# Two conv blocks on one core: the order and the banks of transposes and conv1 between the groups on banks 0 to 3

## The chip, the core and the metric

The kernel runs on one core of a Trainium2 chip. The metric is the device time of one execution, in microseconds. TensorE (PE in the profile, its weight loads PEld) multiplies and transposes; ScalarE (ACT) here moves every result out of PSUM; VectorE (DVE) does the depthwise convolution; SyncE (SP) issues every DMA; GpSimd (POOL) only clears buffers at the start. PSUM, where TensorE's results land, has 8 banks, each 512 fp32 values wide on 128 partitions.

## The reference, cut to what matters

Two blocks of the same shape, one after the other, on x of 32 images, 56 x 56 pixels, 512 channels, all fp32:

```
def _L0_conv_ref(x, ...):            # layer 1: the same, with its own weights
    h = group_conv1x1(x, w1, b1)     # 512 -> 128 channels, 8 groups
    h = jax.nn.relu(bn(h, ...))
    h = channel_shuffle(h, G)
    h = bn(depthwise3x3(h, dw_w, dw_b), ...)
    h = bn(h, ...)
    h = bn(group_conv1x1(h, w2, b2), ...)   # 128 -> 512 channels
    return jax.nn.relu(x + h)
```

The batch norms use given means and variances, so they are folded into weights and biases before the first step.

## The kernel before, in words

An image is cut into 4 units of 14 rows (784 pixels, 7 tiles of 112); there are 128 units. Step `s` of a software pipeline works on several units at once, each at another stage: unit s enters, unit s-3 gets the end of layer 0, unit s-4 the first convolution of layer 1, unit s-6 the end of layer 1. A stage works in two parts, part 0 with 4 tiles (448 pixels) and part 1 with 3 tiles (336 pixels). Steps 0 to 133 exist; the steps 8 to 127 run in a hardware loop of 4 steps a turn. A step has all its stages from step 6 to step 127.

TensorE's work of a step, with the short names used from here on:

- **M0, M1** (`mid_part`, lines 293 to 315): end of layer 0 for parts 0 and 1 of unit s-3. Four accumulating groups in **banks 0 to 3**: second conv (L303), bias (L307), and x added by transposing it onto the sum (L311). M0 starts when the layer 0 results have been copied to `q_sb` (`q_moved[0]`).
- **T00, T01, T10, T11** (`transposes`, line 269): unit s of x turned to channels on partitions; the first figure is the part, the second the pair of 128-channel chunks. Each fills two banks: 8 transposes of L279 in part 0, 6 in part 1.
- **B** (`conv1(1, ...)`): first conv of layer 1 on unit s-4, parts 0 and 1, one bank each (L289 with `mid_sb`).
- **O0, O1** (`out_part`): end of layer 1 for unit s-6: bias (L326), second conv (L333) and the transposed residual (L338), again in **banks 0 to 3**. O0 also waits for the layer 1 copies to `q_sb` (`q_moved[1]`).
- **A** (`conv1(0, ...)`): first conv of layer 0 on unit s (L289 with `xt_sb`).

ScalarE empties each of these: `mid_pair` (L425) twice per M, `out_pair` (L436) twice per O, `x_pair` (L395) once per T, `h_part` (L405) once per part of A and of B, and after each layer's two `h_part` one `tap0` (L415), the first depthwise tap. Its queue is served strictly in the order in which its `step` is written. VectorE does the other 8 taps of each layer (L599), 16 a step, in the order of `TAP_ORDER`: the first tap of its step waits for the `h_part` of layer 0 of the step before, the sixth for that of layer 1.

M0, O0, M1 and O1 follow each other on the same four banks, so each waits until ScalarE has emptied the one before (`mid_ready`, `o_ready`); what TensorE does between two of them is what covers that wait. Before, TensorE's order and banks are:

```
M0 | T00(4,5) B(6,7) | O0 | T01(4,5) | M1 | T10(6,7) | O1 | T11(4,5) A(6,7) | next M0
```

SyncE's step, in queue order: load part 0 of unit s+1 (after M0), four copies of layer 0 (`move`, L209), store part 0 of unit s-6, then load part 1 (after M1), four copies of layer 1, store part 1.

Of the kernel before, what the change touches and what calls it, by code (L numbers as in the profile page):

```python
# [13 lines left out]
IMAGES, H, W, C = 32, 56, 56, 512  # L14
# [23 lines left out]
QUAD = 32  # L38
# [10 lines left out]
PLAIN, HIDDEN, TILED = 0, 1, 2  # L49
ORDERS = 3  # L50
PER = C // GROUPS

# [4 lines left out]
def conv_stack_kernel(nc, x, cols, w1, w2, masks, ident, out):  # L59
# [3 lines left out]
    with ExitStack() as ctx:  # L63
# [15 lines left out]
        w1_sb = sb("w1_sb", [P, LAYERS, CHUNKS, HID // CHUNKS])  # L79
# [81 lines left out]
        def active(s, lag):  # L161
            return not isinstance(s, int) or 0 <= s - lag < TOTAL
# [76 lines left out]
        def _(pe):  # L239
# [43 lines left out]
            def conv1(n, part, src, ready, free):  # L283
                pe.wait_ge(*ready)
                if free is not None:
                    pe.wait_ge(*free)
                a, b = span(part)
                for c in range(CHUNKS):
                    mm = pe.matmul(ps[QUAD * c:QUAD * (c + 1), 6 + part, 0:b - a], w1_sb[:, n, c, :],  # L289
                                   src[:, c, a:b], start=True, stop=True)  # L290
                mm.then_inc(c1_filled[n], 1)

# [50 lines left out]
            def step(s, u, i):  # L343


                here, mid, back, late = (active(s, lag) for lag in (0, LAG_MID, LAG_C1, LAG_OUT))
                w, v, z = s - LAG_MID, s - LAG_C1, s - LAG_OUT

                if mid:
                    if active(s, LAG_OUT + 1):  # L350
                        free = (o_ready, 4 * z)
                    else:
                        free = (mid_ready, 4 * w) if active(s, LAG_MID + 1) else None
                    mid_part(s, u, i, 0, free)
                if here:
                    transposes(s, u, i, 0, 0, 4, (xt_ready, 4 * s) if active(s, 1) else None)
                if back:
                    src = mid_sb[:, (u - LAG_C1) % UNITS, :, :]
                    free = (h_ready[0], 2 * s) if active(s, 1) else (h_ready[1], 2 * v)
                    conv1(1, 0, src, (mid_ready, 4 * v + 2), free)  # L360
                    conv1(1, 1, src, (mid_ready, 4 * v + 4), None)
                if late:
                    out_part(s, u, i, 0, (mid_ready, 4 * w + 2) if mid else (o_ready, 4 * z))
                if here:
                    transposes(s, u, i, 0, 1, 4, (xt_ready, 4 * s + 1))
                if mid:
                    mid_part(s, u, i, 1, (o_ready, 4 * z + 2) if late else (mid_ready, 4 * w + 2))
                if here:
                    if back:
                        free = (h_ready[1], 2 * v + 2)  # L370
                    else:
                        free = (h_ready[0], 2 * s) if active(s, 1) else None
                    transposes(s, u, i, 1, 0, 6, free)
                if late:
                    out_part(s, u, i, 1, (mid_ready, 4 * w + 4) if mid else (o_ready, 4 * z + 2))
                if here:
                    transposes(s, u, i, 1, 1, 4, (xt_ready, 4 * s + 2))
                    if isinstance(s, int) and s == 0:
                        prepare()
                        pe.wait_ge(bias_ready, 1)  # L380
                    conv1(0, 0, xt_sb, (xt_ready, 4 * s + 3), None)
                    conv1(0, 1, xt_sb, (xt_ready, 4 * s + 4), None)
# [4 lines left out]
        @block.scalar  # L387
        def _(act):
            def x_pair(v, part, pair, bank):
                act.wait_ge(t_filled, 4 * v + 2 * part + pair + 1)  # L390
                if not isinstance(v, int) or v > 0:

                    act.wait_ge(c1_filled[0], 2 * (v - 1) + part + 1)
                a, b = span(part)
                nc.scalar.copy(xt_sb[:, 2 * pair:2 * pair + 2, a:b], ps[:, bank:bank + 2, 0:b - a])\  # L395
                  .then_inc(xt_ready, 1)

            def h_part(n, v, uv, part, old):
                act.wait_ge(c1_filled[n], 2 * v + part + 1)
                if old:  # L400

                    act.wait_ge(taps_done[n], LATER_TAPS * (v - 2))
                a, b = span(part)
                r0 = 1 + ROWS * uv + a // W
                nc.scalar.activation(  # L405
                    h_sb[n][:, r0:r0 + (b - a) // W, 1:1 + W],
                    ps[:, 6 + part, 0:b - a].rearrange("p (r w) -> p r w", w=W),
                    ACT.Relu, bias=shift_c[:, HIDDEN, BN * n:BN * n + 1]).then_inc(h_ready[n], 1)

            def tap0(n, y, uy, halves):  # L410
                act.wait_ge(h_ready[n], 2 * (y + 1))
                if halves is not None:

                    act.wait_ge(q_moved[n][uy % 2], Q_DMAS * halves)
                nc.scalar.activation(acc_sb[n][:, uy % 2, :, :], h_sb[n][:, ROWS * uy:ROWS * (uy + 1), 0:W], ACT.Copy,  # L415
                                     scale=taps_sb[:, n, 0:1]).then_inc(tap0_done[n], 1)

            def mid_pair(s, u, part, pair):
                w, uw = s - LAG_MID, (u - LAG_MID) % UNITS
                act.wait_ge(mid_filled, 4 * w + 2 * part + pair + 1)  # L420
                if active(s, LAG_MID + UNITS):

                    act.wait_ge(o_filled, 4 * (w - UNITS + 1))
                a, b = span(part)
                nc.scalar.activation(mid_sb[:, uw, 2 * pair:2 * pair + 2, a:b], ps[:, 2 * pair:2 * pair + 2, 0:b - a],  # L425
                                     ACT.Relu).then_inc(mid_ready, 1)

            def out_pair(s, u, i, part, pair):
                z, slot = s - LAG_OUT, (u - LAG_OUT) % 2
                act.wait_ge(o_filled, 4 * z + 2 * part + pair + 1)  # L430
                if pair == 0 and active(s, LAG_OUT + 2):
                    act.wait_ge(stored[slot][part], 16 * halved(s, u, i, LAG_OUT))
                first, n = PARTS[part]
                src = ps[0:TILE, 2 * pair:2 * pair + 2, 0:P * n].rearrange("p r (t c) -> p r t c", c=P)
                dst = out_sb[0:TILE, slot, first:first + n, 2 * P * pair:2 * P * (pair + 1)]
                nc.scalar.activation(dst.rearrange("p t (r c) -> p r t c", c=P), src, ACT.Relu).then_inc(o_ready, 1)  # L436

            def step(s, u, i):
                here, mid, back, late = (active(s, lag) for lag in (0, LAG_MID, LAG_C1, LAG_OUT))
                if mid:  # L440
                    mid_pair(s, u, 0, 0)
                    mid_pair(s, u, 0, 1)
                if here:
                    x_pair(s, 0, 0, 4)
                if back:
                    for part in range(2):
                        h_part(1, s - LAG_C1, (u - LAG_C1) % UNITS, part, active(s, LAG_C1 + UNITS))
                    tap0(1, s - LAG_C1, (u - LAG_C1) % UNITS,
                         halved(s, u, i, LAG_C1) if active(s, LAG_C1 + 2) else None)
                if late:  # L450
                    out_pair(s, u, i, 0, 0)
                    out_pair(s, u, i, 0, 1)
                if here:
                    x_pair(s, 0, 1, 4)
                if mid:
                    mid_pair(s, u, 1, 0)
                    mid_pair(s, u, 1, 1)
                if here:
                    x_pair(s, 1, 0, 6)
                if late:  # L460
                    out_pair(s, u, i, 1, 0)
                    out_pair(s, u, i, 1, 1)
                if here:
                    x_pair(s, 1, 1, 4)
                    if isinstance(s, int) and s == 0:
                        act.wait_ge(prep, 2)
                        nc.scalar.activation(root_c, inv_c, ACT.Sqrt).then_inc(roots, 1)
                        act.wait_ge(bias_ready, 1)
                        act.wait_ge(borders, LAYERS)
                    for part in range(2):  # L470
                        h_part(0, s, u, part, active(s, UNITS))
                    tap0(0, s, u, halved(s, u, i, 0) if active(s, 2) else None)

            run_steps(act, step, 0, IMAGES, TOTAL - 1 + LAG_OUT)

        @block.vector
# [201 lines left out]
```

## Time and profile before

| | us |
|---|---|
| median of 3 runs (2317.62 to 2322.17) | 2321.2 |
| the profiled execution | 2320.25 |
| its span | 2318.5 |
| what lies around the span | 1.75 |

| engine, whole span | busy us | share |
|---|---|---|
| PE, matmuls and transposes | 2157.5 | 93% |
| PEld, weight loads | 1576.9 | 68% |
| DVE | 1983.0 | 86% |
| ACT | 1724.3 | 74% |

The mean granted clock of TensorE is 0.991. The span has three stretches: parameters and filling of the pipeline up to 98.68 us, the 122 steps with all stages from there to 2232.59 us, and the draining. In the timeline rows a line merges successive instructions of one kind; its first number is the start, its second the time in which any of them was running. The end of a matmul is modelled and overlaps the start of the next, so distances are best taken from start to start.

### The profile page before, as it was taken

What the parts mean: (1) busy time and instruction counts of PE and PEld (TensorE: products, weight loads), DVE (VectorE), ACT (ScalarE), POOL (GpSimd) and SP (SyncE); (2) the same over time, 40 slices, a digit from 0 to 9 for tenths busy, and PEclk for the clock granted to TensorE, in tenths of its full rate; (3) what the DMA queues carried; (4) which work ended last, traced back from release to release, by engine and by line L of the source; (5) the groups of instructions that cost most, each with busy time, mean ns of one, the idle gap of its engine ahead of it and who ended that gap; (6) DMA issues with size and microseconds to landing.
All of it is one profiled execution on the core that took longest, in us unless ns stands there. A gap on an engine that the chain in (4) does not pass through costs nothing.

```text
span 2318.5 us, 67541 instructions
## 1 busy us (share of the span) xinstructions
PE 2157.5 (93%) x26146; PEld 1576.9 (68%) x26146; DVE 1983.0 (86%) x2135; ACT 1724.3 (74%) x2307; POOL 6.9 (0%) x9
## 2 busy tenths in 40 slices
PE   4899999999999999999999999999999999999986
PEld 2667767767667767766776776776776776676665
DVE  5998888888888888888888888888888888888893
ACT  2777777777777777777777777777777777777763
POOL 1000000000000000000000000000000000000000
PEclk7999999999999999999999999999999999999998
DMA  3688888888888887888888888888888888888854
GB/s 105 174 240 230 234 227 230 231 231 227 229 235 227 227 233 224 230 233 226 229 234 226 230 232 231 229 229 234 227 228 232 227 228 232 227 228 235 225 174 151
DMA packets 259739, 514.60 MB, mean 222 GB/s; under 512 B 25984, under 2 KB 26240, under 8 KB 259712
## 3 DMA queue, kind: packets, MB, share of 16 engines
q1 hardware_dynamic: 259712, 514.22, 80.0%
q8 instruction: 19, 0.31, 0.1%
q14 instruction: 8, 0.07, 0.0%
HBM read 205.84 MB, written 205.52 MB: 177 GB/s over the span
## 4 chain that ended last, share of the span: by engine, by line
PE 65%; ACT 17%; issue 13%; DVE 2%; DMA 1%; ACTq 1%; SPq 0%; DVEq 0%
PE ps L311 13%; PE ps L289 12%; PE ps L338 10%; PE ps L303 10%; ACT out_sb L436 9%; PE ps L333 8%; PE ps L326 5%; PE ps L279 4%; ACT mid_sb L425 4%; ACT xt_sb L395 4%; PE ps L307 2%; DVE acc_sb L599 1%; DMA q_sb<-acc_sb 1%; ACTq L390 0%; SPq L209 0%
## 5 line engine op out<-in xcount | busy, mean ns | idle before, releaser
L599 DVE SCALAR_TENSOR_TENSOR acc_sb<-h_sb,taps_sb,acc_sb 128x784 f32<-128x784 f32 x2048 | 1958.2, 1031 | 286.3 <-ACT h_sb L405 279.3
L436 ACT ACTIVATE out_sb<-ps 112x1024 f32<-112x1024 f32 (+1 forms) x512 | 441.5, 914 | 284.2 <-PE ps L338 284.2
L425 ACT ACTIVATE mid_sb<-ps 128x896 f32<-128x896 f32 (+1 forms) x512 | 393.9, 821 | 206.2 <-PE ps L311 206.2
L338 PE MATMUL ps<-ident_sb,mid_sb 128*112 128x128 f32 x3584 | 448.7, 277 | 0.0
L279 PE MATMUL ps<-ident_sb,x_sb 112*128 112x112 f32 x3584 | 429.9, 260 | 13.5 <-DMA x_sb<-x 7.6
L395 ACT COPY xt_sb<-ps 128x896 f32<-128x896 f32 (+1 forms) x512 | 418.3, 818 | 13.7 <-PE ps L279 13.7
L311 PEld LDWEIGHTS ps<-ident_sb,x_sb 112*128 112x128 f32 x3584 | 346.1, 141 | 104.4 <-issue 104.4
L338 PEld LDWEIGHTS ps<-ident_sb,mid_sb 128*112 128x112 f32 x3584 | 386.1, 134 | 33.9 <-issue 0.5
L311 PE MATMUL ps<-ident_sb,x_sb 112*128 112x112 f32 x3584 | 399.6, 263 | 0.0
L279 PEld LDWEIGHTS ps<-ident_sb,x_sb 112*128 112x128 f32 x3584 | 372.2, 142 | 17.8 <-issue 9.2
L405 ACT ACTIVATE h_sb<-ps,shift_c 128x448 f32<-128x448 f32 (+1 forms) x512 | 287.6, 588 | 66.0 <-PE ps L289 34.5
L303 PE MATMUL ps<-q_sb,w_sb 32*128 32x448 f32 (+1 forms) x2048 | 240.9, 539 | 59.6 <-ACT out_sb L436 57.7
L415 ACT ACTIVATE acc_sb<-h_sb,taps_sb 128x784 f32<-128x784 f32 x256 | 243.6, 952 | 18.8 <-DMA q_sb<-acc_sb 0.4
L289 PE MATMUL ps<-xt_sb,w_sb 128*32 128x448 f32 (+1 forms) x2048 | 222.0, 507 | 20.0 <-DVE out_sb L586 8.3
L333 PE MATMUL ps<-w_sb,q_sb 32*112 32x128 f32 x7168 | 240.0, 269 | 0.0
L333 PEld LDWEIGHTS ps<-w_sb,q_sb 32*112 32x112 f32 x7168 | 233.3, 173 | 7.0
L289 PE MATMUL ps<-mid_sb,w_sb 128*32 128x448 f32 (+1 forms) x2048 | 195.1, 499 | 0.0
L303 PEld LDWEIGHTS ps<-q_sb,w_sb 32*128 32x128 f32 x2048 | 80.0, 182 | 155.9 <-ACT out_sb L436 82.1
L307 PE MATMUL ps<-ones_rows,bias_rows 32*128 32x448 f32 (+1 forms) x1024 | 168.5, 636 | 0.0
L326 PE MATMUL ps<-bias_wide,ones_rows 32*112 32x512 f32 (+1 forms) x1024 | 119.2, 455 | 49.2 <-ACT mid_sb L425 38.2
L326 PEld LDWEIGHTS ps<-bias_wide,ones_rows 32*112 32x112 f32 x1024 | 45.7, 168 | 145.5 <-issue 68.1
L289 PEld LDWEIGHTS ps<-xt_sb,w_sb 128*32 128x32 f32 x2048 | 40.9, 108 | 141.5 <-ACT xt_sb L395 113.0
(61 smaller groups left out, 162.9 us busy)
## 6 DMA issues: line engine op xcount, KB each, us to landing
x_sb<-x SPq DMA_DIRECT2D x128, 896.0 KB, 6.0
out<-out_sb SPq DMA_DIRECT2D x128, 896.0 KB, 4.8
q_sb<-acc_sb SPq DMA_DIRECT2D x1024, 98.0 KB, 4.8
x_sb<-x SPq DMA_DIRECT2D x128, 672.0 KB, 6.8
out<-out_sb SPq DMA_DIRECT2D x128, 672.0 KB, 5.0
out_sb<-w SPq DMA_DIRECT2D x1, 128.0 KB, 5.7
ident_sb<-ident SPq DMA_DIRECT2D x1, 64.0 KB, 2.1
out_sb<-w SPq DMA_DIRECT2D x4, 16.0 KB, 4.3
```

Of the source, the lines that this page charges most:

```text
L279: tr = pe.transpose(ps[:, bank + k, TILE * t:TILE * (t + 1)], x_sb[:, uv, first + t, P * c:P * (c + 1)], ident_sb[0:TILE, 0:TILE])
L289: mm = pe.matmul(ps[QUAD * c:QUAD * (c + 1), 6 + part, 0:b - a], w1_sb[:, n, c, :], src[:, c, a:b], start=True, stop=True)
L303: pe.matmul(ps[:, r, 0:b - a], w2_sb[rows, 0, :], q_sb[0][rows, slot, a:b], start=True, stop=False, skip_group_check=True)
L311: tr = pe.matmul(ps[:, c, TILE * t:TILE * (t + 1)], x_sb[:, uw, first + t, P * c:P * (c + 1)], ident_sb[0:TILE, 0:TILE], start=False, stop ...
L326: pe.matmul(ps[0:TILE, r, 0:P * n], ones_rows[rows, 0:TILE], bias_wide[rows, 0:n, :].rearrange("p t c -> p (t c)"), start=True, stop=False ...
L333: pe.matmul(ps[0:TILE, r, P * t:P * (t + 1)], q_sb[1][rows, slot, cut], w2_sb[rows, 1, :], start=False, stop=False, skip_group_check=True)
L338: tr = pe.matmul(ps[0:TILE, r, P * t:P * (t + 1)], mid_sb[:, uz, r, cut], ident_sb[:, :], start=False, stop=True, is_transpose=True, skip_ ...
L395: nc.scalar.copy(xt_sb[:, 2 * pair:2 * pair + 2, a:b], ps[:, bank:bank + 2, 0:b - a])\
L405: nc.scalar.activation(h_sb[n][:, r0:r0 + (b - a) // W, 1:1 + W], ps[:, 6 + part, 0:b - a].rearrange("p (r w) -> p r w", w=W), ACT.Relu, b ...
L425: nc.scalar.activation(mid_sb[:, uw, 2 * pair:2 * pair + 2, a:b], ps[:, 2 * pair:2 * pair + 2, 0:b - a], ACT.Relu).then_inc(mid_ready, 1)
L436: nc.scalar.activation(dst.rearrange("p t (r c) -> p r t c", c=P), src, ACT.Relu).then_inc(o_ready, 1)
L599: nc.vector.scalar_tensor_tensor(out=total, in0=window, scalar=taps_sb[:, n, k:k + 1], in1=total, op0=ALU.mult, op1=ALU.add).then_inc(taps ...
```

## The change

TensorE's order and banks become

```
M0 | B(6,7) | O0 | T00(4,5) T01(6,7) | M1 | T10(4,5) T11(6,7) | O1 | A(4,5) | next M0
```

Layer 0's conv1 now writes banks 4 and 5 in place of 6 and 7 (`C1_BANK`), layer 1's stays in 6 and 7. ScalarE's order of emptying follows: M0, B, first tap of layer 1, O0, T00, T01, M1, T10, T11, O1, A, first tap of layer 0. The waits that guard the banks follow too: B waits for the emptied T11 of the step before, T00 for the emptied A of the step before, T01 for the emptied B, T10 and T11 for the emptied T00 and T01. The number of instructions that compute, and what they compute, stays the same.

```diff
+C1_BANK = (4, 6)
...
-                    mm = pe.matmul(ps[QUAD * c:QUAD * (c + 1), 6 + part, 0:b - a], w1_sb[:, n, c, :],
+                    mm = pe.matmul(ps[QUAD * c:QUAD * (c + 1), C1_BANK[n] + part, 0:b - a], w1_sb[:, n, c, :],
...
-                if here:
-                    transposes(s, u, i, 0, 0, 4, (xt_ready, 4 * s) if active(s, 1) else None)
                 if back:
                     src = mid_sb[:, (u - LAG_C1) % UNITS, :, :]
-                    free = (h_ready[0], 2 * s) if active(s, 1) else (h_ready[1], 2 * v)
-                    conv1(1, 0, src, (mid_ready, 4 * v + 2), free)
+                    conv1(1, 0, src, (mid_ready, 4 * v + 2), (xt_ready, 4 * s) if active(s, 1) else (h_ready[1], 2 * v))
                     conv1(1, 1, src, (mid_ready, 4 * v + 4), None)
                 if late:
                     out_part(s, u, i, 0, (mid_ready, 4 * w + 2) if mid else (o_ready, 4 * z))
                 if here:
-                    transposes(s, u, i, 0, 1, 4, (xt_ready, 4 * s + 1))
+                    transposes(s, u, i, 0, 0, 4, (h_ready[0], 2 * s) if active(s, 1) else None)
+                    if back:
+                        free = (h_ready[1], 2 * v + 2)
+                    else:
+                        free = (xt_ready, 4 * s) if active(s, 1) else None
+                    transposes(s, u, i, 0, 1, 6, free)
                 if mid:
                     mid_part(s, u, i, 1, (o_ready, 4 * z + 2) if late else (mid_ready, 4 * w + 2))
                 if here:
-                    if back:
-                        free = (h_ready[1], 2 * v + 2)
-                    else:
-                        free = (h_ready[0], 2 * s) if active(s, 1) else None
-                    transposes(s, u, i, 1, 0, 6, free)
+                    transposes(s, u, i, 1, 0, 4, (xt_ready, 4 * s + 1))
+                    transposes(s, u, i, 1, 1, 6, (xt_ready, 4 * s + 2))
                 if late:
                     out_part(s, u, i, 1, (mid_ready, 4 * w + 4) if mid else (o_ready, 4 * z + 2))
                 if here:
-                    transposes(s, u, i, 1, 1, 4, (xt_ready, 4 * s + 2))
```

`x_pair` in ScalarE's step moves in the same way, and `h_part` reads bank `C1_BANK[n] + part`.

TensorE's queue from M0 to the start of M1, inside the hardware loop, before (L303, L307, L311 are M0; L279 a pair of transposes; L289 is B; L326, L333, L338 are O0; the rows named ISA and REGISTER_ALU hold the waits):

```order
L303 MATMUL ps<-q_sb,w_sb 128x448 x4
L307 MATMUL ps<-ones_rows,bias_rows 128x448 x4
L311 MATMUL ps<-ident_sb,x_sb 128x112 x16
L274 ISA
L279 MATMUL ps<-ident_sb,x_sb 128x112 x8
L286 REGISTER_ALU
L289 MATMUL ps<-mid_sb,w_sb 32x448 x4
L289 MATMUL ps<-mid_sb,w_sb 32x336 x4
L322 ISA
L326 MATMUL ps<-bias_wide,ones_rows 112x512 x4
L333 MATMUL ps<-w_sb,q_sb 112x128 x16
L338 MATMUL ps<-ident_sb,mid_sb 112x128 x16
```

The same place after (each line number is 3 higher):

```order
L306 MATMUL ps<-q_sb,w_sb 128x448 x4
L310 MATMUL ps<-ones_rows,bias_rows 128x448 x4
L314 MATMUL ps<-ident_sb,x_sb 128x112 x16
L289 ISA
L292 MATMUL ps<-mid_sb,w_sb 32x448 x4
L292 MATMUL ps<-mid_sb,w_sb 32x336 x4
L325 ISA
L329 MATMUL ps<-bias_wide,ones_rows 112x512 x4
L336 MATMUL ps<-w_sb,q_sb 112x128 x16
L341 MATMUL ps<-ident_sb,mid_sb 112x128 x16
```

The 8 transposes of T00 have left the place between M0 and O0; B alone stands there.

TensorE's queue from O1 to the next step's M0, before (L326 to L338 are O1, L279 is T11, L289 with `xt_sb` is A):

```order
L326 MATMUL ps<-bias_wide,ones_rows 112x384 x4
L333 MATMUL ps<-w_sb,q_sb 112x128 x12
L338 MATMUL ps<-ident_sb,mid_sb 112x128 x12
L274 REGISTER_ALU
L279 MATMUL ps<-ident_sb,x_sb 128x112 x6
L284 REGISTER_ALU
L289 MATMUL ps<-xt_sb,w_sb 32x448 x4
L284 REGISTER_ALU
L289 MATMUL ps<-xt_sb,w_sb 32x336 x4
L303 MATMUL ps<-q_sb,w_sb 128x448 x4
```

After, with the end of M1 and both pairs ahead of O1:

```order
L314 MATMUL ps<-ident_sb,x_sb 128x112 x12
L277 REGISTER_ALU
L282 MATMUL ps<-ident_sb,x_sb 128x112 x6
L277 REGISTER_ALU
L282 MATMUL ps<-ident_sb,x_sb 128x112 x6
L325 REGISTER_ALU
L329 MATMUL ps<-bias_wide,ones_rows 112x384 x4
L336 MATMUL ps<-w_sb,q_sb 112x128 x12
L341 MATMUL ps<-ident_sb,mid_sb 112x128 x12
L287 REGISTER_ALU
L292 MATMUL ps<-xt_sb,w_sb 32x448 x4
L287 REGISTER_ALU
```

T11 now stands ahead of O1, and A follows O1 directly.

## Rows read from the trace of the kernel before

**Rows 1.** Busy time by windows, the 122 full steps: window, length, PE, PEld, DVE, ACT, POOL, PEclk, DMA.

```profile
98.68:2232.59 2133.91, 2035.47 (x24889) 1490.62 (x24889) 1867.13 (x1957) 1639.34 (x2196) 0.00 (x0) 1.00 0.83 229
```

**Rows 2.** Groups by form, same window: busy us, mean ns, idle before them and releaser.

```profile
L599 DVE SCALAR_TENSOR_TENSOR acc_sb<-h_sb,taps_sb,acc_sb 128x784 f32<-128x784 f32 x1957 | 1867.6, 1031 | 265.3 <-ACT h_sb L405 265.3
...
L303 PE MATMUL ps<-q_sb,w_sb 32*128 32x336 f32 x976 | 103.4, 493 | 52.1 <-ACT out_sb L436 52.1
L289 PE MATMUL ps<-xt_sb,w_sb 128*32 128x336 f32 x976 | 94.3, 458 | 10.7
...
L326 PE MATMUL ps<-bias_wide,ones_rows 32*112 32x384 f32 x488 | 53.1, 425 | 35.6 <-ACT mid_sb L425 35.6
```

**Rows 3.** Timeline of PE, one step inside the loop: start, busy us, line.

```profile
1008.17 1.03 PE L303 MATMUL ps<-q_sb,w_sb 32*128 32x448 f32 x8
...
1010.93 0.93 PE L279 MATMUL ps<-ident_sb,x_sb 112*128 112x112 f32 x8
1011.79 1.52 PE L289 MATMUL ps<-mid_sb,w_sb 128*32 128x448 f32 x16
1013.25 0.49 PE L326 MATMUL ps<-bias_wide,ones_rows 32*112 32x512 f32 x4
...
1016.34 0.93 PE L279 MATMUL ps<-ident_sb,x_sb 112*128 112x112 f32 x8
1017.74 0.85 PE L303 MATMUL ps<-q_sb,w_sb 32*128 32x336 f32 x8 [0.47 <-ACT out_sb L436]
...
1019.88 0.74 PE L279 MATMUL ps<-ident_sb,x_sb 112*128 112x112 f32 x6
1020.90 0.44 PE L326 MATMUL ps<-bias_wide,ones_rows 32*112 32x384 f32 x4 [0.29 <-ACT mid_sb L425]
...
1023.28 0.74 PE L279 MATMUL ps<-ident_sb,x_sb 112*128 112x112 f32 x6
1023.96 1.82 PE L289 MATMUL ps<-xt_sb,w_sb 128*32 128x448 f32 x16
```

**Rows 4.** Timeline of PE while the pipeline drains: M0, B, O0; then O1, B.

```profile
2248.05 0.98 PE L303 MATMUL ps<-q_sb,w_sb 32*128 32x448 f32 x5 [1.04 <-ACT out_sb L436]
...
2250.90 1.52 PE L289 MATMUL ps<-mid_sb,w_sb 128*32 128x448 f32 x16
2252.35 0.49 PE L326 MATMUL ps<-bias_wide,ones_rows 32*112 32x512 f32 x4
...
2275.39 0.43 PE L326 MATMUL ps<-bias_wide,ones_rows 32*112 32x384 f32 x4 [0.87 <-ACT mid_sb L425]
...
2277.87 0.58 PE L289 MATMUL ps<-mid_sb,w_sb 128*32 128x448 f32 x4
```

**Rows 5.** Timeline of PE while the pipeline fills: A, then M0 without a wait.

```profile
85.61 1.52 PE L289 MATMUL ps<-xt_sb,w_sb 128*32 128x448 f32 x16 [0.33 <-ACT xt_sb L395]
87.12 1.03 PE L303 MATMUL ps<-q_sb,w_sb 32*128 32x448 f32 x8
```

**Rows 6.** Timeline of ACT, the same step as Rows 3: emptying of M0, O0, M1, O1.

```profile
1010.45 1.73 ACT L425 ACTIVATE mid_sb<-ps 128x896 f32<-128x896 f32 x2 [0.61 <-PE ps L311]
...
1015.75 1.94 ACT L436 ACTIVATE out_sb<-ps 112x1024 f32<-112x1024 f32 x2 [0.72 <-PE ps L338]
...
1019.50 1.35 ACT L425 ACTIVATE mid_sb<-ps 128x672 f32<-128x672 f32 x2 [1.02 <-PE ps L311]
...
1022.83 1.51 ACT L436 ACTIVATE out_sb<-ps 112x768 f32<-112x768 f32 x2 [1.36 <-PE ps L338]
```

**Rows 7.** Timeline of SP, the four copies of layer 1 in the same step.

```profile
1020.71 2.44 SPq L209 DMA_DIRECT2D q_sb<-acc_sb  x4
```

**Rows 8.** Line 209, the 122 full steps: from issue to landing of one copy.

```profile
DMA to landing us min/median/max: 2.4/4.9/6.8
```

**Rows 9.** Busy time by windows, a stretch of filling and one of draining (columns as in Rows 1).

```profile
56.39:61.61 5.22, 3.27 (x33) 2.71 (x29) 5.08 (x6) 3.89 (x6) 0.00 (x0) 1.00 0.05 19
2290.00:2296.00 6.00, 5.92 (x52) 5.29 (x52) 1.21 (x2) 1.02 (x1) 0.00 (x0) 0.53 0.24 76
```

More of the change, by code:

```diff
@@ L406, in h_part @@
                     h_sb[n][:, r0:r0 + (b - a) // W, 1:1 + W],
-                    ps[:, 6 + part, 0:b - a].rearrange("p (r w) -> p r w", w=W),
+                    ps[:, C1_BANK[n] + part, 0:b - a].rearrange("p (r w) -> p r w", w=W),
                     ACT.Relu, bias=shift_c[:, HIDDEN, BN * n:BN * n + 1]).then_inc(h_ready[n], 1)
@@ L442, in step @@
                     mid_pair(s, u, 0, 1)
-                if here:
-                    x_pair(s, 0, 0, 4)
                 if back:
@@ L453, in step @@
                 if here:
-                    x_pair(s, 0, 1, 4)
+                    x_pair(s, 0, 0, 4)
+                    x_pair(s, 0, 1, 6)
                 if mid:
@@ L458, in step @@
                 if here:
-                    x_pair(s, 1, 0, 6)
+                    x_pair(s, 1, 0, 4)
+                    x_pair(s, 1, 1, 6)
                 if late:
@@ L463, in step @@
                 if here:
-                    x_pair(s, 1, 1, 4)
                     if isinstance(s, int) and s == 0:
```

## The prediction

> **What bounds the kernel now.** I read the busy time by windows first. Of the span, 2133.91 us are the 122 full steps, so a step lasts 2133.91 / 122 = 17.49 us; TensorE is busy in 16.68 us of it, VectorE in 15.30, ScalarE in 13.44, the DMA engines in 83%, and the granted clock is 1.00 [rows 1]. The groups by form say where TensorE's rest goes: 52.1 us ahead of M1, waiting for the emptied O0, 35.6 us ahead of O1, waiting for the emptied M1, and 10.7 us ahead of the second part of A, in all 98.4 us or 0.81 us a step. VectorE's idle time, 265.3 us, ends each time with ScalarE's `h_part`, so it waits for the rest and the rest not for it [rows 2]. TensorE and its waits for the four shared banks set the length of a step.
>
> The busy time of a matmul contains its tail in the pipeline, so part of each wait is booked as work. I therefore take lengths from start to start [rows 3]: M0 2.76 us (1008.17 to 1010.93), a pair of part 0 0.86 (1010.93 to 1011.79), B 1.46, O0 3.09, T01 with the wait behind it 1.40 (1016.34 to 1017.74), M1 2.14, T10 with its wait 1.02, O1 2.38, a pair of part 1 without a wait 0.68 (1023.28 to 1023.96). The two waits are then 1.40 - 0.86 = 0.54 and 1.02 - 0.68 = 0.34 us.
>
> Here a rule of the Trainium skill can be weighed. The page "Trainium Kernel Development and Optimization", section Best Practices, says not to judge the distance to the limit by the matmuls' busy time but by the weight loads' share (and the arithmetic rate). By busy time alone 0.81 us a step could go and the end would be 2221.8 us; by the weight loads' share, 70% in these steps, there would be far more. The trace sides with the rule on the first point, since the start-to-start distances show more waiting than the idle column does; how much of the other 30% could go, no row shows.
>
> **The change, part by part.** What is computed stays, so the new step is a sum of blocks in the new order, each with the length that it has in a place where it doesn't wait and where the same kind of work follows.
>
> M0 followed by B: 2.85 us (2248.05 to 2250.90), against 2.76 with a transpose behind it, so this new seam costs 0.09 [rows 4]. B followed by O0: 1.46 [rows 3]. O0: 3.09 [rows 3]. T00 and T01: 2 x 0.86 = 1.72 [rows 3]. M1: 2.14 [rows 3]. T10 and T11: 2 x 0.68 = 1.36 [rows 3]. O1 followed by a conv1: 2.48 (2275.39 to 2277.87), against 2.38, a seam of 0.10 [rows 4]. A followed by M0: 1.51 (85.61 to 87.12) [rows 5]. The sum is 16.61 us, 0.88 below 17.49.
>
> This holds only if the new covers are long enough. From the end of a block to the end of its emptying it takes, from ScalarE's rows against the start of TensorE's next block [rows 3, 6]:
> M0 1.25 us (1012.18 - 1010.93), now covered by B alone, 1.46: 0.21 to spare.
> O0 1.35 (1017.69 - 1016.34), covered by T00 and T01, 1.72: 0.37 to spare.
> M1 0.97 (1020.85 - 1019.88), covered by T10 and T11, 1.36: 0.39 to spare.
> O1 1.06 (1024.34 - 1023.28), covered by A, 1.51: 0.45 to spare.
> So the short covers, one pair each after O0 and M1, get a second pair, and the long ones, T00 with B and T11 with A, give one up. The tightest is M0's. That very order, M0, B, O0, stands already in the drain, and O0 starts there 1.45 us after B with no idle time in its row [rows 4].
>
> ScalarE must be free for this. Its emptying of all four blocks begins after idle time that TensorE ended, 0.61, 0.72, 1.02 and 1.36 us [rows 6]. After the change two copies of x, about 0.9 us each, stand between the emptying of O0 and that of M1, where one stood; TensorE takes 0.32 us longer to get there (1.72 against 1.40), and the old idle time of 1.02 absorbs the rest: 1.02 + 0.32 - 0.9 = 0.44 left. Ahead of O1 the same count gives 1.36 + 0.34 - 0.7 = 1.0. Ahead of O0 one copy leaves (+0.9 for ScalarE) and one pair leaves (-0.86): unchanged. A no longer waits for the last copy of x, since T11 is emptied before O1. SyncE's queue keeps its order; its issues follow M0, O0, M1 and O1 as before.
>
> VectorE needs 15.30 us a step and would have 16.61, so 1.3 us of its 2.17 idle stay. The five taps between the two `h_part` it waits for fill more than the shorter way from A to B, hence one wait a step in place of two, with no cost.
>
> The DMA engines would be busy in 0.83 x 17.49 / 16.61 = 87%. The copies of layer 1 are the tight ones: SyncE issues them from 0.83 us after M1 ends (1020.71 - 1019.88), the fourth about 1.8 later [rows 3, 7], and they land after 4.9 us by median, 6.8 at most [rows 8], so 7.6 to 9.5 us after M1. O0 follows after 1.36 + 2.48 + 1.51 + 2.85 + 1.46 = 9.66 us. The median clears that by 2 us, the worst copy by 0.2.
>
> The 122 steps: 122 x 0.88 = 107 us less. Filling and draining: the draining order is unchanged. In filling, the pairs now alternate between two sets of banks, which no row prices; I take 0, with at most 2 us either way. Against the profiled execution's own time: 2320.25 - 107 = 2213 us; the median of the runs is 1 us above that execution, which I leave inside the range.
>
> If the seams cost nothing, a step is 16.42 and the end is 2190. That is the low bound.
>
> **The rivals.** *A short cover or a late copy keeps part of the wait.* If ScalarE comes to M0 0.4 us later than now, O0 waits 0.2; if the copies always take the 6.8 us and stretch by the fuller DMA engines (87 / 83, 0.3 us), O0 waits as much [rows 7, 8]. 0.2 to 0.26 us a step is 24 to 32 us: 2237 to 2245. For it speak the two small reserves, against it the idle-free O0 in the drain and the median landing.
>
> *The length of a step is held by something else and the waits only move*: about 2320. It would need a path around VectorE or the DMAs that TensorE's idle column hides. Against it: in 122 full steps TensorE's idle time names only ScalarE [rows 2].
>
> *The clock falls, and the end is slower.* T00 and T01 now follow directly on O0's own transposes, about 3.5 us of nothing but transposes. If TensorE went to its lower level (1.2 instead of 2.4 GHz) in that stretch, the 16 transposes of the two pairs would take twice their 1.72 us: 16.61 + 1.72 = 18.33 a step, 0.84 above now, or 2320 + 102 = 2422 us. It decides from about 8 transposes a step at the lower level (8 x 0.107 = 0.86 us). That level is in the trace: 0.53 was granted from 2290 to 2296 us, after a wait of several us. Against it speaks a stretch of 5.22 us in the filling with little but transposes and 1.9 us of idle time, all at 1.00 [rows 9]. The rule behind it is the Trainium skill's, "TensorE: Matmul & The Clock Gate", Part 4: PE-mode transpose, which says that transposes don't count as activity that opens the clock. By that rule the time would be this rival's; the row from the filling says otherwise.
>
> **How the numbers follow.** The forecast, 2213 us with 2190 to 2228 of its own, has 0.76. Waits that stay in part, 2237 to 2245, have 0.17. No change, 0.03. The clock, 2422, has 0.04. A measurement of this kernel can tell about 0.2% (5 us) from no change. Faster by more is the sum of the first two, 0.93; within it 0.03; slower 0.04. The range of 8 in 10 goes from the free seams, 2190, to the end of the second case, 2245.
>
> **What would show it.** In the profile after: a full step of 16.6 us; no idle time named for ScalarE ahead of the second conv of M1 or the bias of O1; A with no gap between its parts; DMA at 0.87; VectorE idle 1.3 us a step, in one place. Idle time ahead of O0 for ScalarE's `mid_pair` would show that B alone is too short a cover, and one for the copies that the DMA reserve is used up. A granted clock under 1.00 in the full steps would show the last rival. The seams show in M0 to B and O1 to A: 2.85 and 2.48 us; if M1 or O0 grow when more transposes follow, my lengths, taken from other neighbours, are wrong.

## The result, and the profile after

The changed kernel takes 2178.69 us (median of 4 runs, 2177.55 to 2179.42) against 2319.61 for the kernel before in the same comparison: a ratio of 0.9391, 95% interval 0.9375 to 0.9408. That is faster, as forecast, but by 141 us where 107 were forecast, and 11 us below the low end of the range.

The page of the kernel after; engine rows, then the chain of work that ended last:

```profile
PE 2113.1 (97%) x26146; PEld 1584.5 (73%) x26146; DVE 1976.9 (91%) x2135; ACT 1716.3 (79%) x2307; POOL 6.9 (0%) x9
...
PE 94%; DVE 2%; ACT 1%; DMA 1%; SPq 1%; issue 0%; ACTq 0%; DVEq 0%
```

The chain now runs almost wholly through TensorE. Busy time of the kernel after in the window of the 122 full steps, which answers to [rows 1]:

```profile
99.62:2093.61 1993.99, 1992.72 (x24892) 1499.51 (x24888) 1861.23 (x1957) 1631.44 (x2197) 0.00 (x0) 1.00 0.89 245
```

A step lasts 1993.99 / 122 = 16.34 us, 1.15 less than before, and TensorE is busy in all but 1.3 us of the 1994. The groups by form of the kernel after, same window, which answer to [rows 2]:

```profile
L599 DVE SCALAR_TENSOR_TENSOR acc_sb<-h_sb,taps_sb,acc_sb 128x784 f32<-128x784 f32 x1957 | 1862.2, 1027 | 132.0 <-ACT h_sb L406 131.9
...
L306 PE MATMUL ps<-q_sb,w_sb 32*128 32x336 f32 x976 | 103.4, 493 | 0.0
...
L292 PE MATMUL ps<-xt_sb,w_sb 128*32 128x336 f32 x980 | 91.8, 446 | 0.0
...
L329 PE MATMUL ps<-bias_wide,ones_rows 32*112 32x384 f32 x488 | 53.4, 425 | 0.0
```

All three waits, 52.1, 35.6 and 10.7 us before, are gone. The timeline of TensorE in one step of the kernel after, which answers to [rows 3] (M0, B, O0, the pairs T00 and T01, M1, the pairs T10 and T11, O1, A, the next M0):

```profile
1015.62 1.03 PE L306 MATMUL ps<-q_sb,w_sb 32*128 32x448 f32 x8
...
1018.47 1.52 PE L292 MATMUL ps<-mid_sb,w_sb 128*32 128x448 f32 x16
1019.92 0.49 PE L329 MATMUL ps<-bias_wide,ones_rows 32*112 32x512 f32 x4
...
1023.01 1.70 PE L282 MATMUL ps<-ident_sb,x_sb 112*128 112x112 f32 x16
1024.64 0.85 PE L306 MATMUL ps<-q_sb,w_sb 32*128 32x336 f32 x8
...
1026.77 1.31 PE L282 MATMUL ps<-ident_sb,x_sb 112*128 112x112 f32 x12
1028.02 0.44 PE L329 MATMUL ps<-bias_wide,ones_rows 32*112 32x384 f32 x4
...
1030.49 1.52 PE L292 MATMUL ps<-xt_sb,w_sb 128*32 128x448 f32 x16
1031.95 1.03 PE L306 MATMUL ps<-q_sb,w_sb 32*128 32x448 f32 x8
```

From start to start, forecast in brackets: M0 2.85 (2.85), B 1.45 (1.46), O0 3.09 (3.09), the 16 transposes 1.63 (1.72), M1 2.13 (2.14), the 12 transposes 1.25 (1.36), O1 2.47 (2.48), A 1.46 (1.51). Five blocks were right within 0.01 us and three were too long.

ScalarE in the same step, the emptying of M0, O0, M1 and O1, which answers to [rows 6]:

```profile
1017.89 1.73 ACT L426 ACTIVATE mid_sb<-ps 128x896 f32<-128x896 f32 x2 [0.57 <-PE ps L314]
...
1022.42 1.94 ACT L437 ACTIVATE out_sb<-ps 112x1024 f32<-112x1024 f32 x2 [0.71 <-PE ps L341]
...
1026.40 1.35 ACT L426 ACTIVATE mid_sb<-ps 128x672 f32<-128x672 f32 x2 [0.44 <-PE ps L314]
...
1029.94 1.51 ACT L437 ACTIVATE out_sb<-ps 112x768 f32<-112x768 f32 x2 [0.96 <-PE ps L341]
```

Each block is empty before the next one on banks 0 to 3 starts: O0 by 1019.92 - 1019.62 = 0.30 us, M1 by 1024.64 - 1024.36 = 0.28, O1 by 0.27, the next M0 by 0.50. The copies of layer 1, which answer to [rows 8]:

```profile
DMA to landing us min/median/max: 2.4/4.5/6.0
```

They land no later than before, though the DMA engines are busier (0.89 of the time, against 0.83).

### The profile page after: what moved, and what is told of

Same layout as the page of the kernel before. It is cut to its first block, busy times and chain, and to the rows that moved or that the text cites. A ratio compares the mean times of both kernels' runs of the same rounds, so it can differ in the third digit from the quotient of the medians.

```text
span 2177.3 us, 67542 instructions
## 1 busy us (share of the span) xinstructions
PE 2113.1 (97%) x26146; PEld 1584.5 (73%) x26146; DVE 1976.9 (91%) x2135; ACT 1716.3 (79%) x2307; POOL 6.9 (0%) x9
## 4 chain that ended last, share of the span: by engine, by line
PE 94%; DVE 2%; ACT 1%; DMA 1%; SPq 1%; issue 0%; ACTq 0%; DVEq 0%
PE ps L341 19%; PE ps L314 17%; PE ps L292 17%; PE ps L282 15%; PE ps L306 10%; PE ps L336 9%; PE ps L329 5%; PE ps L310 2%; DVE acc_sb L599 1%; DMA q_sb<-acc_sb 1%; ACT out_sb L437 1%; SPq L212 1%; DMA x_sb<-x 0%; ACT mid_sb L426 0%; PE ps L269 0%
## 5 line engine op out<-in xcount | busy, mean ns | idle before, releaser
L314 PEld LDWEIGHTS ps<-ident_sb,x_sb 112*128 112x128 f32 x3584 | 347.3, 142 | 104.2 <-issue 104.2
L314 PE MATMUL ps<-ident_sb,x_sb 112*128 112x112 f32 x3584 | 401.1, 264 | 0.0
L396 ACT COPY xt_sb<-ps 128x896 f32<-128x896 f32 (+1 forms) x512 | 392.8, 829 | 9.6 <-PE ps L282 9.2
L282 PE MATMUL ps<-ident_sb,x_sb 112*128 112x112 f32 x3584 | 388.1, 260 | 10.6 <-DMA x_sb<-x 8.4
L282 PEld LDWEIGHTS ps<-ident_sb,x_sb 112*128 112x128 f32 x3584 | 358.7, 142 | 14.4 <-issue 12.7
L406 ACT ACTIVATE h_sb<-ps,shift_c 128x448 f32<-128x448 f32 (+1 forms) x512 | 273.8, 586 | 53.4 <-PE ps L292 34.3
L292 PE MATMUL ps<-xt_sb,w_sb 128*32 128x448 f32 (+1 forms) x2048 | 196.4, 501 | 9.4 <-DVE out_sb L586 8.3
L292 PEld LDWEIGHTS ps<-xt_sb,w_sb 128*32 128x32 f32 x2048 | 53.4, 109 | 97.2 <-issue 82.5
```

The source lines that it names most:

```text
L282: tr = pe.transpose(ps[:, bank + k, TILE * t:TILE * (t + 1)], x_sb[:, uv, first + t, P * c:P * (c + 1)], ident_sb[0:TILE, 0:TILE])
L292: mm = pe.matmul(ps[QUAD * c:QUAD * (c + 1), C1_BANK[n] + part, 0:b - a], w1_sb[:, n, c, :], src[:, c, a:b], start=True, stop=True)
L314: tr = pe.matmul(ps[:, c, TILE * t:TILE * (t + 1)], x_sb[:, uw, first + t, P * c:P * (c + 1)], ident_sb[0:TILE, 0:TILE], start=False, stop ...
L406: nc.scalar.activation(h_sb[n][:, r0:r0 + (b - a) // W, 1:1 + W], ps[:, C1_BANK[n] + part, 0:b - a].rearrange("p (r w) -> p r w", w=W), AC ...
```

## The experiments

All times are medians, against the kernel before as it ran beside them on the same chip. The changed kernel itself did not run beside them, so where a run is compared with it, its 2178.69 us and its ratio of 0.9391 are meant. The questions: is it the order or the banks; do the parts add; and why were the pairs of transposes shorter than forecast? "Change" means here a place in TensorE's queue where a transpose is followed by another kind of matmul; the expectations call it a seam.

### The banks alone

The line with the minus is the changed kernel's order, the one with the plus that of this run: T00 and T11 go back to their old places on TensorE and ScalarE.

```diff
-B | O0 | T00 T01 | M1 | T10 T11 | O1 | A
+T00 B | O0 | T01 | M1 | T10 | O1 | T11 A      # banks as changed: T00, T10, A in 4 and 5
```

> The banks of the change with the order of before: T00(4,5) B(6,7) | O0 | T01(6,7) | M1 | T10(4,5) | O1 | T11(6,7) A(4,5). Three theories. Waits: the gain is the three waits on emptied banks, which the order alone removes; here they all stay (0.54 us ahead of M1, 0.35 ahead of O1, 0.29 inside A), a step stays at 17.5 us and the time at 2320, within 5. Runs: transposes in longer runs go faster by themselves; nothing is joined here, so 2320 too. Banks: the dealing of the banks frees something; then the time is near 2179.

Measured: 2321.21 us against 2320.02, ratio 1.0006 (0.9996 to 1.0015). The three waits are as before; the groups by form of this kernel from 200 to 2000 us, some 103 steps:

```profile
L306 PE MATMUL ps<-q_sb,w_sb 32*128 32x336 f32 x817 | 86.9, 493 | 43.7 <-ACT out_sb L439 43.7
L292 PE MATMUL ps<-xt_sb,w_sb 128*32 128x336 f32 x824 | 79.6, 458 | 9.0
...
L329 PE MATMUL ps<-bias_wide,ones_rows 32*112 32x384 f32 x412 | 44.8, 425 | 30.1 <-ACT mid_sb L428 30.1
```

That is 0.42, 0.09 and 0.29 us a step, the idle times of [rows 2] (52.1, 10.7 and 35.6 us over 122 steps). The new dealing of the banks only makes the order possible; it brings nothing by itself.

### The first half of the order

```diff
-B | O0 | T00 T01 | M1 | T10 T11 | O1 | A
+B | O0 | T00 T01 | M1 | T10 | O1 | T11 A
```

> Banks of the change; of the order only the first half: B | O0 | T00 T01 | M1 | T10 | O1 | T11 A. Waits: the 0.54 us ahead of M1 go, the 0.35 ahead of O1 and the 0.29 in A stay, and no seam is added since four changes from transposes to other matmuls stand in a step before and after: 122 x 0.54 = 66 us less, 2254. Seams cost as I predicted (0.09 more for M0 to B): 2265. Runs: half of what the waits don't explain comes on top, so 2245 or less.

Measured: 2259.79 us against 2320.02, 60 us less, ratio 0.974 (0.9723 to 0.9756). The same groups, some 106 steps:

```profile
L306 PE MATMUL ps<-q_sb,w_sb 32*128 32x336 f32 x848 | 89.8, 493 | 0.0
L292 PE MATMUL ps<-xt_sb,w_sb 128*32 128x336 f32 x848 | 81.9, 458 | 9.4
...
L329 PE MATMUL ps<-bias_wide,ones_rows 32*112 32x384 f32 x424 | 46.5, 426 | 30.9 <-ACT mid_sb L428 30.9
```

Only the wait ahead of M1 is gone. By the starts of M0 a step lasts 17.00 us, 0.49 less. The time lies between the 2254 of the theory of waits and the 2265 with my extra 0.09 a step. But both used 0.54 us for the wait, and the step of [rows 3] has a long one: its idle time is 0.47 us, where the mean of the full steps is 52.1 / 122 = 0.43 [rows 2]. With a mean wait of 0.50 the theory of waits gives 122 x 0.50 = 61 us less, 2259, and the extra 0.09 gives 2270; the measured 2259.79 sides with the first.

### The second half of the order

```diff
-B | O0 | T00 T01 | M1 | T10 T11 | O1 | A
+T00 B | O0 | T01 | M1 | T10 T11 | O1 | A
```

> Banks of the change; of the order only the second half: T00 B | O0 | T01 | M1 | T10 T11 | O1 | A. Waits: the 0.35 us ahead of O1 and the 0.29 in A go, the 0.54 ahead of M1 stays: 122 x 0.64 = 78 us less, 2242; the gains of this run and of the first half together are the whole gain of 141 us, within 8. Seams as I predicted (0.10 for O1 to A): 2254. Runs: 2235 or less.

Measured: 2240.66 us against 2320.02, 79 us less, ratio 0.9656 (0.9639 to 0.9672). The same groups, some 107 steps:

```profile
L306 PE MATMUL ps<-q_sb,w_sb 32*128 32x336 f32 x856 | 90.7, 493 | 45.9 <-ACT out_sb L439 45.9
...
L292 PE MATMUL ps<-xt_sb,w_sb 128*32 128x336 f32 x856 | 80.1, 446 | 0.0
...
L329 PE MATMUL ps<-bias_wide,ones_rows 32*112 32x384 f32 x428 | 46.6, 425 | 0.0
```

Now only the wait ahead of M1 is left. A step lasts 16.83 us, 0.66 less, which is the theory of waits (0.64) and not mine (0.54). The two halves give 60 + 79 = 139 us, the whole change 141; in a step 0.49 + 0.66 = 1.15 us, which is what the whole change takes off. So the waits add, and the order as a whole adds none of the cost of changes that I had charged.

### Four changes and five

Two kernels with the banks of before and B split in its parts B0 and B1; they differ in the order within one gap.

```diff
-B | O0 | T00 T01 | M1 | T10 T11 | O1 | A
+T00 B0 | O0 | T01 B1 | M1 | T10 T11 | O1 | A    # e4: four changes a step
+T00 B0 | O0 | B1 T01 | M1 | T10 T11 | O1 | A    # e5: five
```

> Banks of before (A and B in 6 and 7), B split: T00 B0 | O0 | T01 B1 | M1 | T10 T11 | O1 | A; the first tap of layer 1 stands after the emptying of M1. T00 with B0 covers M0 by 1.6 us, T01 with B1 covers O0 by 1.4, against 1.25 and 1.35 needed. Four changes from transposes to other matmuls a step (T00 to B0, T01 to B1, T11 to O1, O1 to A), as in the changed kernel. Theory that a step is 96 ns a transpose, the blocks' own lengths, and 93 ns for each such change: same as the changed kernel, 16.34 us a step and 2179, up to 10 more where T01 with B1 is too short a cover by some hundredths. A theory of joined pairs (the gain needs two pairs in a row): T00 and T01 are apart here, so 0.09 us a step more, 2190.

> As e4_four_seams, but B1 ahead of T01 in the same gap: O0 | B1 T01 | M1. The same work, banks and waits, one change from transposes to other matmuls more (O0 to B1 and T01 to M1 in place of T01 to B1). Theory of 93 ns a change: 0.09 us a step or 11 us more than e4, plus what a change from other matmuls back to transposes costs (that of M0 is in the blocks' own lengths): 11 to 30 us more. If seams cost nothing: the same as e4 within 5 us.

Measured: e4 2200.73 us, e5 2216.21 us, against 2320.59; ratios 0.9482 (0.9466 to 0.9498) and 0.9549 (0.9533 to 0.9565). The timeline of TensorE in e4: T01, B1, M1:

```profile
1017.71 0.93 PE L282 MATMUL ps<-ident_sb,x_sb 112*128 112x112 f32 x8
1018.57 0.77 PE L292 MATMUL ps<-mid_sb,w_sb 128*32 128x336 f32 x8
1019.27 0.85 PE L306 MATMUL ps<-q_sb,w_sb 32*128 32x336 f32 x8
```

and in e5: the transposes of O0, B1, T01, M1:

```profile
1006.67 1.96 PE L341 MATMUL ps<-ident_sb,mid_sb 128*112 128x128 f32 x16
1008.56 0.77 PE L292 MATMUL ps<-mid_sb,w_sb 128*32 128x336 f32 x8
1009.26 0.98 PE L282 MATMUL ps<-ident_sb,x_sb 112*128 112x112 f32 x8
1010.18 0.85 PE L306 MATMUL ps<-q_sb,w_sb 32*128 32x336 f32 x8
```

The same work in another order costs 15.5 us more: 0.15 a step, or 18 us, of which some 2 come back behind the loop. The transposes of O0 last 1.89 us to B1 where they last 1.80 to T01 (1015.91 to 1017.71 in e4), and T01 lasts 0.92 where it lasts 0.86. So one change costs about 0.09 us, and the way back to transposes 0.06 more.

My number for e4 itself, 2179 to 2189, missed: 2200.73. Its transposes are as expected, but B in two pieces takes 0.89 + 0.70 = 1.59 us a step where it takes 1.45 in one. That is the 0.14 us by which its step (16.48) is longer; why two pieces take more was not tested. The theory that two pairs must stand in a row (2190) does not explain the miss either: T00 and T01, apart, take 0.86 each, and M0 loses the 0.09 that T01 gains.

### A small matmul between two pairs

```diff
+                    if late:
+                        pe.wait_ge(*free)
+                        pe.matmul(ps[:, 6, 0:16], w2_sb[0:QUAD, 0, :], q_sb[0][0:QUAD, (u - LAG_MID) % 2, 0:16], start=True, stop=True)   # e6
+                        pe.matmul(ps[:, 6, 0:16], ident_sb[:, :], ident_sb[:, 0:16], start=True, stop=True)   # e7, in its place
                     transposes(s, u, i, 0, 1, 6, free)
```

> The changed kernel with one small added matmul between T00 and T01 in the full steps, on 32 rows of the array, 16 columns wide, its result overwritten by T01. Theory of seams: the 93 ns of the change to it, its own two passes of some tens of ns, and the way back to transposes: 0.15 to 0.4 us a step, 18 to 50 us more than the changed kernel. If the two pairs in a row have no advantage of their own: under 0.06 us a step, 7 us.

> As e6_tile_between, with the added matmul on all 128 rows and columns of the array. If the seam comes from the 32-row tile, which the weight load of the next transpose must wait for, this one costs clearly less than e6. If any change between transposes and other matmuls costs the same, both are alike within 5 us.

Measured: e6 2298.0 us (2290.6 to 2312.4), ratio 0.9907 (0.988 to 0.9933); e7 2255.4 us, but its four runs go from 2216.7 to 2262.8, so no ratio is given; against 2320.59. Both are far more than expected, and the spread is new. The trace of e7 is of the run of 2262.8 us, so its total is not explained for the other three. The place itself behaves as expected; TensorE in e6, T00, the added matmul, T01, M1:

```profile
1006.65 0.93 PE L282 MATMUL ps<-ident_sb,x_sb 112*128 112x112 f32 x8
1007.51 0.39 PE L373 MATMUL ps<-q_sb,w_sb 32*128 32x16 f32 x2
1007.83 0.99 PE L282 MATMUL ps<-ident_sb,x_sb 112*128 112x112 f32 x8
1008.75 0.85 PE L306 MATMUL ps<-q_sb,w_sb 32*128 32x336 f32 x8
```

and in e7:

```profile
1015.52 0.93 PE L282 MATMUL ps<-ident_sb,x_sb 112*128 112x112 f32 x8
1016.28 0.31 PE L373 MATMUL ps<-ident_sb 128*128 128x16 f32 x2
1016.44 0.96 PE L282 MATMUL ps<-ident_sb,x_sb 112*128 112x112 f32 x8
1017.34 0.85 PE L306 MATMUL ps<-q_sb,w_sb 32*128 32x336 f32 x8
```

Ahead of a matmul on 32 rows the 8 transposes take 0.86 us, ahead of one on the whole array 0.76 (and the same 0.76 in the trace of e11 below). So the change costs 0.09 us where the next matmul uses a part of the array: the 32 rows of M and O, and the 32 output columns of A and B, which make M0 and O1 longer by 0.09 and 0.10. It costs nothing where the next matmul uses all of it. The rows of the weight loads show where the time goes. In e11 and in e6, the load of the added matmul:

```profile
1058.59 0.30 PEld L373 LDWEIGHTS ps<-ident_sb 128*128 128x128 f32 x2
```

```profile
1007.51 0.29 PEld L373 LDWEIGHTS ps<-q_sb,w_sb 32*128 32x128 f32 x2
```

The load for the whole array starts 0.09 us ahead of its matmul (1058.68), while the last transpose still streams; the load for 32 rows starts with its matmul (1007.51). The rest of the time of e6 and e7 came from elsewhere. In the trace of e6, A and then the next M0:

```profile
335.86 1.52 PE L292 MATMUL ps<-xt_sb,w_sb 128*32 128x448 f32 x16
343.28 1.88 PE L306 MATMUL ps<-q_sb,w_sb 32*128 32x448 f32 x8 [5.89 <-issue]
```

Eight times in each of the two traces TensorE stands still for 4.6 to 6.0 us at the head of a turn of the hardware loop, waiting for nothing that the profile names, and its granted clock is at the lower level for some microseconds after (0.50 from 343.3 to 347.0 us in e6). The queue of instruction packets is the difference. In the DMA part of the page of e7:

```profile
q8 instruction: 92, 1.51, 0.3%
```

It has 92 packets (e6 too) where the kernels before and after have 19. They come with the stalls; the same row of e6 for the window from 336 to 405 us, inside the turn that begins with the stall above:

```profile
q8 instruction: 9, 0.15, 1.1%
```

From 410 to 600 us, in turns without a stall, there is none. Nine packets for each of eight stalls are 72 of the 73 that are new. So a turn either fetches nothing or fetches anew for its whole length. In the traces a turn has 1682 records on TensorE in the changed kernel and 16 more, 1698, in e6 and e7; the 36 more of the expectations below were a count from the source. Two kernels tell the length of the loop from an effect of the added matmul itself.

```diff
-                for r in range(CHUNKS):                          # the bias of mid_part
+                for r in range(CHUNKS if part == 0 else 0):      # e10: e7 less the bias of M1
...
-                    if late:
+                    if late and u == 0:                          # e11: e7's matmul in one step of four
```

> As e7_full_between (the added matmul on the whole array between T00 and T01), but the four bias matmuls of M1 are left out, so part 1 of layer 0 lacks its bias. A turn of the hardware loop then has 1686 records on TensorE (matmuls, weight loads, register and branch instructions) by my count, against 1682 in the changed kernel, 1718 in e6 and e7. Theory that the stalls of 5 to 6 us in e6 and e7 at the head of a turn are instruction fetches of a loop body that outgrew what TensorE keeps: no such stall, 19 instruction packets, a steady step of 16.1 to 16.5 us, 2150 to 2200 us. Theory that the added matmul between transposes makes them: the stalls stay, 50 us or more on top.

> As e7_full_between, but the added matmul stands only in the first step of each turn: 1691 records a turn by my count, nothing left out. Fetch theory: no stall if what is kept holds 1691, and 0.19 us in each fourth step, 6 us more than the changed kernel, 2185; if the border lies below that, stalls again and some 60 us more. Theory that the added matmul makes the stalls: a quarter of them, 15 us more, 2200.

Measured: e10 2183.91 us, ratio 0.9418 (0.9402 to 0.9433); e11 2186.88 us, ratio 0.9426 (0.941 to 0.9441); against 2319.25. Neither has a stall in its full steps, and both have the old count of packets, as the page of e11 shows:

```profile
q8 instruction: 19, 0.31, 0.1%
```

e10 has the added matmul in every step, so that is not what stalls; the length of the loop's body is. My counts were a little high: in the traces a turn has 1666 records in e10 and 1686 in e11. By these the border lies between 1686 and 1698.

### A longer emptying of M0

```diff
+                if part == 0:
+                    nc.scalar.activation(mid_sb[:, uw, 2 * pair, a:b], ps[:, 2 * pair, 0:b - a], ACT.Relu)
+                    nc.scalar.activation(mid_sb[:, uw, 2 * pair + 1, a:b], ps[:, 2 * pair + 1, 0:b - a],
+                                         ACT.Relu).then_inc(mid_ready, 1)
...
```

> The changed kernel, but ScalarE empties M0 with four activations of one bank instead of two of two banks, so each fixed cost is paid twice more: about 0.2 to 0.3 us each, M0 is empty 0.4 to 0.6 us later. In the changed kernel O0 starts 0.30 us after the emptying of M0 ended (1019.92 against 1017.89 + 1.73). Theory that a wait is what the emptying needs less what covers it: 0.1 to 0.3 us a step ahead of O0, 12 to 37 us more than the changed kernel. If something else than B covers M0, or ScalarE has no fixed cost to pay: within 5 us.

Measured: 2178.61 us against 2317.42, ratio 0.9401 (0.9385 to 0.9416): no clear difference from the changed kernel, where 12 to 37 us were expected. ScalarE's first and last of the four, then TensorE's O0:

```profile
1016.23 0.55 ACT L429 ACTIVATE mid_sb<-ps 128x448 f32<-128x448 f32 x1 [0.57 <-PE ps L314]
...
1017.52 0.56 ACT L430 ACTIVATE mid_sb<-ps 128x448 f32<-128x448 f32 x1
```

```profile
1018.26 0.49 PE L329 MATMUL ps<-bias_wide,ones_rows 32*112 32x512 f32 x4
```

The four take 1018.08 - 1016.23 = 1.85 us against 1.73 for two: successive activations start 0.43 us apart though each is booked with 0.55, so two more of them cost 0.12 us and not 0.4 to 0.6. O0 still starts 0.18 us after the end. The run did not get to the point that it was made for, a cover that is too short; it shows only that 0.12 us of the 0.30 can go for nothing.

### The bias first

```diff
                 for r in range(CHUNKS):
-                    pe.matmul(..., w2_sb[rows, 0, :], q_sb[0][rows, slot, a:b], start=True, ...)     # then the bias
+                    pe.matmul(..., bias_rows[rows, 0, ...], ones_rows[rows, 0:b - a], start=True, ...)   # then the conv
```

> The changed kernel with the bias ahead of the second conv in M0 and M1, as in O0 and O1. TensorE is without idle time now, so its own blocks set the step. In O0 the bias (512 columns) takes 0.33 us to the next block, in M0 it stands last and takes 0.66 us to the transposes. If the cost is the place, up to 0.2 us a step less, 2155; if the bias only hides the tail of the conv, the same within 5 us, or up to 10 us more.

Measured: 2179.17 us against 2317.42, ratio 0.9402 (0.9386 to 0.9418), the same as the changed kernel. TensorE from M0's start to its transposes:

```profile
1029.42 0.47 PE L306 MATMUL ps<-ones_rows,bias_rows 32*128 32x448 f32 x4
...
1030.58 1.75 PE L314 MATMUL ps<-ident_sb,x_sb 112*128 112x112 f32 x16
```

1.16 us, as with the bias last (0.50 + 0.66). No version beat the changed kernel.

## Why the prediction was wrong

**What bounds the kernel** was right: TensorE and its waits for the four shared banks. In the kernel after, 94% of the chain that ended last is TensorE's.

**The waits.** Right, and shown part by part: the first half of the order removes the one ahead of M1, the second half those ahead of O1 and in A, together 139 us. Taking start-to-start distances and not the idle column was right too: in the full steps the idle column had 98 us, and 140 came (2133.91 - 1993.99).

**The step that failed** is the length of the pairs, "T00 and T01: 2 x 0.86 = 1.72" and "T10 and T11: 2 x 0.68 = 1.36". They took 1.63 and 1.25 us. Each of my lengths ended where a matmul on a part of the array began, so each contained one change. From the rows: 8 transposes 0.86 us [rows 3], 16 transposes 1.63, so a transpose takes (1.63 - 0.86) / 8 = 0.096 us and the change 0.86 - 8 x 0.096 = 0.09. Two pairs in a row contain it once, and I had charged it twice. The same error can be seen from its other side: I booked 0.09 for M0 to B and 0.10 for O1 to A as new costs of the order. They are real at those places (2.85 and 2.47 us measured), but the same cost left two others. Before and after there are four such changes in a step; my sum has six. The five-change kernel shows what a real fifth one costs, 0.15 us with the way back.

The trace of before had the sign already. While the pipeline fills, at 83.97 us, T10 and T11 stand in a row, and the 12 transposes are busy for 1.31 us, where two pairs apart are busy for 2 x 0.74 = 1.48 [rows 3].

**The size of it.** 0.09 + 0.11 from the pairs, 0.05 from A and 0.02 from roundings are the 0.27 us between 16.61 and 16.34; times 122 that is 33 of the 34 us. The pairs alone are 24 us and lead only to 2189, the low end. That end was right by luck: "if the seams cost nothing" took 0.19 off M0 and O1, where the cost is real, and left 0.20 too much in the pairs, where it is not. What brought the time below the range is A, 6 us, with 2 or 3 of roundings and 1.3 of filling and draining. A's 1.51 was the shortest of four lengths in the filling (1.51, 1.79, 2.18, 2.60 us); in the three others the idle time ahead of M0 names the copies to `q_sb`. So does the weight load of M0 in the shortest, in the trace of the kernel before:

```profile
87.12 0.31 PEld L303 LDWEIGHTS ps<-q_sb,w_sb 32*128 32x128 f32 x8 [0.60 <-DMA q_sb<-acc_sb]
```

In a full step the same row has 0.55 us, with no releaser named. By this row the 0.05 us too much in "A followed by M0" was a wait for a copy. In the full steps A takes 1.46, like B.

**The covers.** Right. Forecast reserves 0.21, 0.37, 0.39 and 0.45 us; measured 0.30, 0.28, 0.27 and 0.50. M0's is longer since the 0.09 of its new end counts for it, O1's for the same reason less the 0.05 of A, and those of the pairs are shorter by what the pairs were overrated. The rule itself, that a wait is what the emptying needs less what covers it, no run tested with a cover made too short, but the two waits of before fit it: 1.35 - 0.86 = 0.49 and 0.97 - 0.68 = 0.29 us, against 0.54 and 0.34. ScalarE's idle time ahead of M1's emptying was forecast at 0.44 and is 0.44, ahead of O1's at 1.0 and is 0.96.

**VectorE** kept 1.08 us of idle time a step (132.0 / 122), forecast 1.3 for the longer step, and nearly always in one place.

**The DMA engines and the copies.** A share of 0.89 (forecast 0.87 at the longer step; 0.83 x 17.49 / 16.34 is 0.89). I feared that copies would land later; their median fell from 4.9 to 4.5 us. In the full steps TensorE waited for them for 1.3 us in all, in one step at the beginning.

**Filling and draining.** The filling costs 0.94 us more, within the 2 us I had left for it; the draining, for which I had taken nothing, costs 2.2 less.

**The rivals.** No wait of a short cover stayed, so 2237 to 2245 fell. "The waits only move" fell: they went. The clock stayed at 1.00 through the full steps, with 3.4 us of nothing but transposes in each of them. TensorE's first work in the kernel after, ahead of any other matmul, shows more:

```profile
7.46 3.22 PE L282 MATMUL ps<-ident_sb,x_sb 112*128 112x112 f32 x16 [7.46 <-DMA x_sb<-x]
11.65 1.37 PE L282 MATMUL ps<-ident_sb,x_sb 112*128 112x112 f32 x12 [0.97 <-DMA x_sb<-x]
```

The first 16 transposes follow each other at 0.19 us, as the 16 do that come after the stall shown above for e6, at the lower level (345.46 to 348.48); the next 12 at 0.10, as in the full steps, with a granted clock of 1.00. So nothing but transposes went before the rise from the lower to the higher level. The rule of the Trainium skill that stood behind that rival ("TensorE: Matmul & The Clock Gate", Part 4: PE-mode transpose, that transposes don't count as activity) does not hold for these fp32 transposes.

**The weighed rule.** The Trainium skill's advice ("Trainium Kernel Development and Optimization", Best Practices) to mistrust the matmuls' busy time was right in its direction. By busy time 98 us of the full steps could go; 140 went. How much the weight loads' share (75% in the full steps after) leaves, no run here shows.

## What to carry to other kernels

Where an engine waits for banks to be emptied, write down what each wait needs and what covers it, and deal the work in between by that: here 5.8 us of cover a step were enough for four waits of about 1.0 to 1.4 us, and only their distribution was wrong. A length taken from start to start contains the cost of what follows; before adding such lengths in a new order, take the same kind of work in two sizes and separate the part that grows from the part that doesn't. Count the places where a cost occurs in both orders, and charge only the difference.

## What the runs showed of the hardware

**A change from transposes to a part of the array costs about 0.09 us**, and none was seen to a matmul on all of it (0.86 against 0.76 us for the same 8 transposes). The Trainium skill ("TensorE: Matmul & The Clock Gate", Part 2: What happens when you issue a matmul) says that a weight load is pulled ahead of running matmuls if its row groups don't conflict with them, or if it goes to the background weight buffer. The traces agree that loads are pulled ahead, by 0.09 us for a matmul on the whole array, and show that this does not happen after a transpose for a matmul on a part of it. But A and B use all rows and 32 columns and pay the same, so the row groups alone don't explain it. Why stays open.

**The body of the hardware loop nearly fills what TensorE keeps of its instructions.** With 1682 to 1686 records a turn no instruction is fetched again; with 1698 there were eight stalls of 4.6 to 6.0 us in some 2000 us, and 73 more packets of 16 KB (1.51 - 0.31 MB), nine in each stalled turn. In e6 they cost 44 us of idle time, and with the lower clock after each about 60 of the 119 us over the changed kernel; 122 x 0.47 = 57 more are spent at the place itself. The Trainium skill ("Runtime: NRT & Kernel Launch", Instruction fetch mechanics) says that TensorE's instruction memory is refilled in 16 KiB blocks and that a jump to a block which isn't there must wait for a DMA. The size of the packets and the place of the stalls agree. The page's 2048 instructions for TensorE would leave room at 1698 records; but nine blocks of 16 KB are more than 1698 records fill at the page's 256 instructions a block, so the records need not be all that is fetched. Why only some turns stall, with one to four between them that don't, no run here shows.
